# Moving the small start-up loads to the GpSimd DMA queue, ahead of the weight conversions

## The edit

The identity, the mask, the three attention weights (now one tensor of 128x1536) and Wo are loaded on the GpSimd queue, between the first two x chunks and the weight conversions. Before, they were on the SyncE queue. The decay and the biases stay there. The conversions are cut in other places: gate rows 0:3, up 0:3, gate 3:12, up 3:7, up 7:12, down; before, gate 0:3, up 0:3, gate 3:12, up 3:12, down. Each weight load waits for the conversion that covers it.

```diff
-        ld_idn = dma("sync", idn[:, :], idn_h, tag="ld_idn")
         ld_dec = dma("sync", ktok4[0:1, 131:195], dec_h[None, :], tag="ld_dec")
...
-        ld_mask = dma("sync", mask[:, :], mask_h, tag="ld_mask")
         x_load_ops = {}
         for n in range(min(2, NCH)):
             buf = xA if n % 2 == 0 else xB
             x_load_ops[n] = dma(
                 "gpsimd", buf.ap().rearrange("p (s d) -> p s d", s=NSUB),
                 x_h[:, n * NSUB:(n + 1) * NSUB, :], tag="ldx%d" % n)
+        ld_idn = dma("gpsimd", idn[:, :], idn_h, tag="ld_idn")
+        ld_mask = dma("gpsimd", mask[:, :], mask_h, tag="ld_mask")
+        ld_wqkv = dma("gpsimd", x1[0:128, 5120:5120 + 3 * ND * DS], wqkv_h,
+                      tag="ld_wqkv")
+        ld_wo = dma("gpsimd", x1[0:65, 4096:4096 + D], wo_h, tag="ld_wo")
...
-        cv_wg_a = dma("gpsimd", wg_s[0:3], wgT_h[0:3], tag="cv_wg_a")
-        cv_wu_a = dma("gpsimd", wu_s[0:3], wuT_h[0:3], tag="cv_wu_a")
-        cv_wg_b = dma("gpsimd", wg_s[3:], wgT_h[3:], tag="cv_wg_b")
-        cv_wu_b = dma("gpsimd", wu_s[3:], wuT_h[3:], tag="cv_wu_b")
+        cv_g = {}
+        cv_u = {}
+        for gl, gh, ul, uh in ((0, 3, 0, 3), (3, 12, 3, 7), (None, None, 7, 12)):
+            if gl is not None:
+                g = dma("gpsimd", wg_s[gl:gh], wgT_h[gl:gh], tag="cv_wg%d" % gl)
+                for i in range(gl, gh):
+                    cv_g[i] = g
+            u = dma("gpsimd", wu_s[ul:uh], wuT_h[ul:uh], tag="cv_wu%d" % ul)
+            for i in range(ul, uh):
+                cv_u[i] = u
         cv_wd = dma("gpsimd", wd_s, wdT_h, tag="cv_wd")
...
-        sw_wq = split_w("wq", wqh, wql, 128, ND * DS, 5120,
-                        lambda st: dma("sync", st, wqT_h, tag="ld_wq"))
...
+        sw_wq = split_w("wq", wqh, wql, 128, ND * DS, 5120, ld_wqkv)
+        sw_wk = split_w("wk", wkh, wkl, 128, ND * DS, 5632, ld_wqkv)
+        sw_wv = split_w("wv", wvh, wvl, 128, ND * DS, 6144, ld_wqkv)
+        sw_wo = split_w("wo", woh, wol, 65, D, 4096, ld_wo)
```

More of the change, by code:

```diff
@@ L112, in build @@
     x_h = nc.dram_tensor("x", [SUB, T_core // SUB, D], F32, kind="ExternalInput").ap()
-    wqT_h = nc.dram_tensor("wqT", [128, ND * DS], F32, kind="ExternalInput").ap()
-    wkT_h = nc.dram_tensor("wkT", [128, ND * DS], F32, kind="ExternalInput").ap()
-    wvT_h = nc.dram_tensor("wvT", [128, ND * DS], F32, kind="ExternalInput").ap()
+    wqkv_h = nc.dram_tensor("wqkvT", [128, 3 * ND * DS], F32, kind="ExternalInput").ap()
     wo_h = nc.dram_tensor("wo_pad", [DS + 1, D], F32, kind="ExternalInput").ap()
@@ L209, in build, with split_w @@
                 x_h[:, n * NSUB:(n + 1) * NSUB, :], tag="ldx%d" % n)
-        def split_w(name, hbuf, lbuf, rows, cols, off, load_fn):
+        ld_idn = dma("gpsimd", idn[:, :], idn_h, tag="ld_idn")
[3 more added lines that the diff above has]
+        ld_wo = dma("gpsimd", x1[0:65, 4096:4096 + D], wo_h, tag="ld_wo")
+        def split_w(name, hbuf, lbuf, rows, cols, off, ld):
             stage = x1[0:rows, off:off + cols]
-            ld = load_fn(stage)
             hi = p.add("scalar", lambda e: e.copy(hbuf[0:rows, 0:cols], stage),
@@ L595, in ffn @@
                               wg_s[hc // 2],
-                              deps=[gate_par.get(par),
-                                    cv_wg_a if hc // 2 < 3 else cv_wg_b],
+                              deps=[gate_par.get(par), cv_g[hc // 2]],
                               tag="lwg%d_%d" % (c, hc))
@@ L601, in ffn @@
                               wu_s[hc // 2],
-                              deps=[up_par.get(par),
-                                    cv_wu_a if hc // 2 < 3 else cv_wu_b],
+                              deps=[up_par.get(par), cv_u[hc // 2]],
                               tag="lwu%d_%d" % (c, hc))
@@ L888, in _tile_w @@
         return np.ascontiguousarray(wt.transpose(1, 0, 2).reshape(128, ND * DS))
-    wqT = _tile_w(L0_attn_Wq)
-    wkT = _tile_w(L0_attn_Wk)
-    wvT = _tile_w(L0_attn_Wv)
+    wqkvT = np.ascontiguousarray(np.concatenate(
+        [_tile_w(L0_attn_Wq), _tile_w(L0_attn_Wk), _tile_w(L0_attn_Wv)], axis=1))
     wo_pad = np.ascontiguousarray(
@@ L911 @@
     shared = {
-        "wqT": wqT, "wkT": wkT, "wvT": wvT, "wo_pad": wo_pad,
+        "wqkvT": wqkvT, "wo_pad": wo_pad,
         "bq": np.asarray(L0_attn_bq, dtype=np.float32),
```

## The computation

```python
q = x @ Wq.T + bq;  k = x @ Wk.T + bk;  v = x @ Wv.T + bv     # 1024 -> 64
d = sigmoid(decay)
S = d[None, :, None] * S + v_t[:, :, None] * k_t[:, None, :]  # for each of 4096 steps
o = einsum('bij,bj->bi', S, q_t)
x = layernorm(x + (x + o @ Wo.T + bo))
wg, wu, wd = w_gate / 127, w_up / 127, w_down / 127           # int32, 3072 hidden
x = layernorm(x + (x + (silu(x @ wg.T) * (x @ wu.T)) @ wd.T))
```

## The kernel as it stood

| | before |
|---|---|
| median of 3 runs | 2539.58 us |
| the profiled execution's own time | 2540.99 us |
| span of its slowest core, the one profiled | 2539.4 us |
| TensorE busy | 2290.6 us (90%) |
| mean granted TensorE clock of that core | 0.968 |
| DMA share in each 20 us from 0 to 180 us | 0.96 to 1.09 |
| TensorE busy, 0 to 240 us | 47.8 us |
| decay tables on VectorE | 5.19 to 17.71 us |
| transposes and splits of x, chunk 0 | from 48.0 us |

### Profiler output for the unedited kernel

How to read it: one execution, slowest core, us unless ns; L and a number is a source line. 1 busy time by engine, 2 the same in 40 slices (tenths; PEclk the granted TensorE clock), 3 DMA queues, 4 the chain that set the end, 5 groups by cost and what they waited for, 6 DMA issues and landing times.

```text
span 2539.4 us, 30669 instructions; the slowest of 8 cores (2520.2 to 2539.4 us)
## 1 busy us (share of the span) xinstructions
PE 2290.6 (90%) x11429; PEld 1085.9 (43%) x11429; DVE 537.9 (21%) x1082; ACT 382.7 (15%) x595; POOL 253.8 (10%) x241
## 2 busy tenths in 40 slices
PE   1125999999999999999999999999999999989995
PEld 1012444544444444544454444544454444434442
DVE  1005121321230321321230321321230321220002
ACT  0001122101220122101220122101220122101100
POOL 0000111001110111001110111001110111001100
PEclk9756999999999999999999999999999999999998
DMA  9991111231223221231123211232213221132212
GB/s 157 114 117 65 50 67 59 96 113 67 67 79 99 88 67 59 92 117 67 67 82 98 87 67 58 92 117 67 67 46 98 90 67 58 59 116 81 78 50 75
DMA packets 62820, 206.79 MB, mean 81 GB/s; under 512 B 7121, under 2 KB 7249, under 8 KB 61074
## 3 DMA queue, kind: packets, MB, share of 16 engines
q1 hardware_dynamic: 56258, 152.40, 18.8%
q0 software_dynamic: 6416, 52.43, 10.2%
HBM read 206.90 MB, written 35.65 MB: 96 GB/s over the span
## 4 chain that ended last, share of the span: by engine, by line
PE 84%; another core or an unknown queue 5%; DMA 4%; DVE 4%; issue 1%; ACT 1%; DVEq 0%; SPq 0%; ACTq 0%; POOLq 0%
PE pb L613 25%; PE pb L629 25%; PE pb L695 24%; PE pb L295 3%; DMA wd<-wd_s 2%; DMA mask<-maskT 2%; PE pb L458 2%; PE pb L530 1%; PE pb L262 1%; PE pb L328 1%; DVE aoTl L436 1%; PE pb L394 0%; PE pb L386 0%; DVE htmp L646 0%
## 5 line engine op out<-in xcount | busy, mean ns | idle before, releaser
L695 PE MATMUL pb<-wd,hTh 128*128 128x512 bf16 x1536 | 582.1, 379 | 21.7 <-DMA wd<-wd_s 11.9
L613 PE MATMUL pb<-x1Th,wg 128*128 128x512 bf16 x1536 | 584.1, 380 | 6.8 <-ACT sg L639 5.5
L613 PE MATMUL pb<-x1Tl,wg 128*128 128x512 bf16 x1536 | 583.2, 380 | 0.0
L629 PE MATMUL pb<-x1Th,wu 128*128 128x512 bf16 x1536 | 582.1, 379 | 0.0
L629 PE MATMUL pb<-x1Tl,wu 128*128 128x512 bf16 x1536 | 582.1, 379 | 0.0
L695 PE MATMUL pb<-wd,hTl 128*128 128x512 bf16 x1536 | 582.0, 379 | 0.0
L646 DVE SCALAR_TENSOR_TENSOR htmp<-pb,sg 128x512 f32<-128x512 f32 x192 | 132.7, 691 | 1043.4 <-PE pb L629 1023.2
L661 POOL TENSOR_TENSOR hTl<-htmp,hTh 128x512 bf16<-128x512 f32 x192 | 229.0, 1193 | 1180.1 <-ACT hTh L654 1180.1
L695 PEld LDWEIGHTS pb<-wd,hTh 128*128 128x128 bf16 x1536 | 150.1, 98 | 206.0 <-issue 34.9
L613 PEld LDWEIGHTS pb<-x1Th,wg 128*128 128x128 bf16 x1536 | 150.4, 98 | 191.0 <-issue 14.6
L629 PEld LDWEIGHTS pb<-x1Th,wu 128*128 128x128 bf16 x1536 | 150.3, 98 | 181.2
(11 more groups left out here) (119 smaller groups left out, 1127.0 us busy)
## 6 DMA issues: line engine op xcount, KB each, us to landing
wg<-wg_s SPq DMA_DIRECT2D x96, 512.0 KB, 3.2
wu<-wu_s SPq DMA_DIRECT2D x96, 512.0 KB, 3.5
wd<-wd_s SPq DMA_DIRECT2D x192, 256.0 KB, 2.6
out<-x POOLq DMA_DIRECT2D x32, 512.0 KB, 3.4
xA<-x POOLq DMA_DIRECT2D x4, 2048.0 KB, 8.4
xB<-x POOLq DMA_DIRECT2D x4, 2048.0 KB, 8.7
wd_s<-wdT POOLq DMA_DIRECT2D x1, 6144.0 KB, 190.6
wg_s<-wgT POOLq DMA_DIRECT2D x1, 4608.0 KB, 88.8
```

The lines of the kernel that those rows point to most:

```text
L613: lambda e, off=off, dc=dc, xsrc=xsrc, rot=rot, xi=xi: e.matmul(PS[rot][:, 0:512], wg[:, off:off + 128], xsrc[:, dc * CHUNK:(dc + 1) * CHUNK],
L629: lambda e, off=off, dc=dc, xsrc=xsrc, rot=rot, xi=xi: e.matmul(PS[rot][:, 512:1024], wu[:, off:off + 128], xsrc[:, dc * CHUNK:(dc + 1) * ...
L695: lambda e, hc=hc, s=s, par=par, hsrc=hsrc, xi=xi, pbase=pbase: e.matmul(PS[pbase + s // 2][:, (s % 2) * 512:(s % 2 + 1) * 512], hsrc[:, h ...
```

## On the chip

New time over old: 0.9739, so faster.

The changed kernel takes 2470.11 us (median of all 9 runs) against 2539.67 us before (all 10 runs). The ratio is 0.9739, with a 95% interval of 0.9705 to 0.9774. The ratios and the times of the experiments leave out the runs in which the cores of one die showed a clearly lower clock than the others; of the changed kernel that leaves five runs at 2466.6 to 2470.1 us and one at 2494.4. The profiled execution took 2470.59 us, with a span of 2468.7 us on its slowest core, which is another core than before (4, not 5).

What follows compares the result with a forecast made beforehand. Small SyncE loads were taken to bound the start; moving them saves some 127 us (2412 us), but crawling feed-forward weight loads leave 83 us saved of 2539.5: 2456 us expected, range 2428 to 2482.

Steps and rivals of the forecast that it cites:

- What bounded the start before: Before the first gate product at 250.5 us: small SyncE loads set the time, Wq, Wk, Wv, Wo landing some 38 us apart.
- The gain at the first gate product: Feed-forward's start: score products near 70 us instead of 197.4, plus 53 us, so about 123 us, saving some 127 us.
- What is given back: Feed-forward's weight loads crawl beside the conversions; the fourth lands about 195 us, so it runs as if begun at 167 us.
- the 2412 forecast for the move without anything given back: Whole kernel: the earlier first gate product alone saves some 127 us, giving 2412 us, not all of it kept.
- The range of 38 to 57 us per load: Feed-forward's weight loads on the SyncE queue: 38 to 57 us each if they share as Wk and Wo did.
- The strongest way to a slower time: Moved loads drag the conversions out and the third pair's loads crawl too: 2590 us; chance of slower 0.02.

## Review

### Why the prediction was right

The time fell from 2539.67 to 2470.11 us; 2456 was forecast, with a range of 2428 to 2482. The main cause, as the runs show it: the small loads at the start no longer take turns with the weight conversions' packets (4.1 us each on average) and have all landed by 23.6 us in place of 193.0, which puts TensorE 128.5 us ahead at the feed-forward's first gate product; the feed-forward's first weight loads then take those same turns, 40 us each, and give back 49.4 us in two waits and some 6 us more in the products after each wait, which ran at a lower clock.

- **What bounded the start before.** The forecast said that the small loads on the SyncE queue did, landing in steps of 38 us beside the conversions. That was right; the reason, which the forecast did not give, is the packets. From 60 to 190 us the trace before has 462 packets of the conversions and 464 of the SyncE queue. With the conversions alone asked for in rows of 8 KB (packets of 0.6 us in place of 4.1), and every load left on its old queue, the kernel before took 2404.1 us, and the small loads landed 6 us apart.
- **The gain at the first gate product.** The forecast was 123 us, by adding transposes, projections and the stretch from the score products on. It came at 122.0. The score products started at 70.7 us, where 70 was said; the stretch from there took 51.3 us, where 53 was taken over from before.
- **What is given back.** The forecast was that the feed-forward's own loads would crawl, 38 to 57 us each, and that the fourth, landing near 195 us, would hold the second pair of hidden blocks. The first three took 40 us each on average and the fourth 44, and the fourth ended TensorE's wait of 37.8 us at 202.6 us. With the conversions in short packets, the changed kernel had no such wait and took 2416.5 and 2417.0 us, close to the 2412 forecast for the move without anything given back. With those four loads cut into half rows, twice the packets for the same bytes, it took 2489.8 and 2490.2 us.
- **Where the 14 us between 2456 and 2470 are.** The fourth load landed 8 us later than forecast. The forecast does not say how its 195 was added up; four loads of 40 us from 38.1 would have landed at 198, and why the fourth took 44 was not followed. The clock was not in the sum: it fell to 0.50 in the wait, and the 16 up products after it took 6.34 in place of 3.45 us, 2.9 us more. 75.9 us ahead at those products became 73.0 behind them and 70.7 at the end; these 2.3 us were not followed. Together they are 13 of the 14.
- **The range of 38 to 57 us per load** was taken from two loads: Wk, 128 rows of 2 KB, took 38 us, and Wo, 65 rows of 4 KB, 28.5, half of 57. For a load of 128 rows, 4 KB in a row cost no more than 2 KB (40 against 38 us); why Wo's 65 rows took more than half of that was not followed. The choice mattered little: at 57 us each the fourth load would still have been under way when the conversions ended near 200 us, and their end would have set when it landed. So it was in the run with half rows, where TensorE's wait ended at 198.7 us.
- **The strongest way to a slower time**, a third pair of hidden blocks whose weight loads crawl too, did not come. These loads were issued at 138.0 and 141.5 us and stood behind the fourth load until 202.6 us, but the conversions ended then, at 202.8. The second of them landed at 211.3 us, ahead of the gate product that needs this pair, at 220.8. The conversions were not dragged out: the last took 181.7 us to land, against 190.6 before.
- **The new cuts** of the conversions, that is, which rows one DMA converts, were given no weight in the sum, rightly: with the old cuts the changed kernel took 2469.95 us.

### What to carry to other kernels

When a small load lands late beside a bulk transfer, count packets of both queues in that stretch before moving the load: if the counts are equal, each of its packets waits for one of the bulk's, and the bulk's packet length sets the price. Moving loads ahead of the bulk shifts the wait to the next loads that run beside it; here 49.4 us of the 128.5 gained went that way, and more to the clock. Asking for the bulk in shorter runs made every load short at once: 2404.1 us from that edit alone, against 2470.1 from the move.

### What the runs showed of the hardware

- A conversion from DRAM to DRAM over a contiguous block of megabytes went in packets of 33 KB written, 4.6 us each (29 KB and 4.1 us on average, with the tiny packets of its queue counted in). Asked for as rows of 8 KB read, it went in packets of 4 KB written, 0.59 us each, and the down conversion took 203.9 us to land in place of 181.7; its engines also moved more for the other queue in that time (from 60 to 190 us 4.13 MB in place of 1.72).
- Beside packets of 0.59 us, loads that stood behind one another landed 7.5 and 7.1 us apart, where 9 turns of 0.59 and their own packet's 0.25 us (13.4% of 130 x 16 us over 1120 packets) would be 7.6. A load alone on its queue landed 14.5 us after its issue; what fills the other 7 us is open.
- On the GpSimd queue the move itself has a price that the long packets hid: the identity lands behind two x chunks of 2 MB, at 19.7 us, and the decay tables, which need it, start at 20 us in place of 5. With short packets in both, TensorE starts the transposes of x at 32.5 us with the loads moved and at 22.6 with them left, the first gate product at 122.6 and 112.4 us, and the kernels take 2416.5 and 2404.1 us.
